# A histogram of destinations from one-hot arrays of 64 by 50 values in place of 128 by 25

### What is the reference?

```python
def _L0_gnn_ref(h, edge_src, edge_dst):
    n = h.shape[0]
    deg = jax.ops.segment_sum(jnp.ones((edge_dst.shape[0],), dtype=h.dtype), edge_dst, num_segments=n)
    deg = jnp.maximum(deg, 1.0)
    res = h
    tmp = h
    for i in range(N_LAYERS):
        tmp = _sage_mean_layer(tmp, edge_src, edge_dst, deg)
        res = res + tmp / (1.0 + i)
    return res
...
edge_index = jnp.stack([src, dst])
x = _layernorm(x + _L0_gnn_ref(x, src, dst), axis=-1)
x = _layernorm(x + _L1_gnn_ref(x, edge_index), axis=-1)
...
```

### Which lines change?

The low part now has 6 bits and the high part covers 50 half tiles. `hlo` has 25 x 64 values and `hhi` 25 x 50 for each chunk, and the histogram is a tile of 64 x 50. It is copied out of PSUM; two products with the identity put its even and its odd columns on partitions 0 to 63 and 64 to 127 of a second PSUM tile, and `cnt` is copied from that. `ident` and `halved` are fp32.

```diff
--- before.py
+++ after.py
@@ -25,6 +25,7 @@
 UPW = W // RB
 CAP = 64
 HIST_COLS = 25
+HALF = 64
 BLK = 32
 WIDE = 11
 NWINB = 3
@@ -297,8 +298,8 @@
                     dve.memset(ones[:], 1.0).then_inc(split, 1)
                     dve.wait_ge(loaded, 16)
 
-                    dve.tensor_scalar(dlo[:], dsts[:], P - 1, None, ALU.bitwise_and).then_inc(split, 1)
-                    dve.tensor_scalar(dhi[:], dsts[:], 7, None, ALU.arith_shift_right).then_inc(split, 1)
+                    dve.tensor_scalar(dlo[:], dsts[:], HALF - 1, None, ALU.bitwise_and).then_inc(split, 1)
+                    dve.tensor_scalar(dhi[:], dsts[:], 6, None, ALU.arith_shift_right).then_inc(split, 1)
                     dve.wait_ge(split, 3)
                     dve.tensor_copy(dlof[:], dlo[:]).then_inc(split, 1)
                     dve.tensor_copy(dhif[:], dhi[:]).then_inc(split, 1)
@@ -311,14 +312,17 @@
 
             next_stage()
             with ExitStack() as c1:
-                hlo = [sb(f"hlo{i}", [125, HIST_COLS, P], BF16, c1) for i in range(2)]
-                hhi = [sb(f"hhi{i}", [125, HIST_COLS, NTILE], BF16, c1) for i in range(2)]
+                hlo = [sb(f"hlo{i}", [125, HIST_COLS, HALF], BF16, c1) for i in range(2)]
+                hhi = [sb(f"hhi{i}", [125, HIST_COLS, 2 * NTILE], BF16, c1) for i in range(2)]
+                halved = sb("halved", [HALF, 2 * NTILE], F32, c1)
+                tile_ps = psum("tile_ps", [P, 512], c1)
                 zb = sb("zb", [P, P], BF16, c1)
                 count_ps = psum("count_ps", [P, 512], c1)
                 zeroed = sem("zeroed", c1)
                 hot = [sem(f"hot{i}", c1) for i in range(2)]
                 hot_used = [sem(f"hot_used{i}", c1) for i in range(2)]
-                counted, degrees = sem("counted", c1), sem("degrees", c1)
+                counted, degrees, kept_halves, joined_halves = (
+                    sem(n, c1) for n in ("counted", "degrees", "kept_halves", "joined_halves"))
                 halves = sem("halves", c1)
                 PAIRS = NCHUNK // 2
 
@@ -350,12 +354,12 @@
                     def _(dve):
                         def one_hots(b, cols):
                             dve.tensor_tensor(
-                                hlo[b][:], iol[0:125, :].unsqueeze(1).to_broadcast([125, HIST_COLS, P]),
-                                dlof[:, cols].unsqueeze(2).to_broadcast([125, HIST_COLS, P]), ALU.is_equal,
+                                hlo[b][:], iol[0:125, 0:HALF].unsqueeze(1).to_broadcast([125, HIST_COLS, HALF]),
+                                dlof[:, cols].unsqueeze(2).to_broadcast([125, HIST_COLS, HALF]), ALU.is_equal,
                             ).then_inc(hot[b], 1)
                             dve.tensor_tensor(
-                                hhi[b][:], iol[0:125, 0:NTILE].unsqueeze(1).to_broadcast([125, HIST_COLS, NTILE]),
-                                dhif[:, cols].unsqueeze(2).to_broadcast([125, HIST_COLS, NTILE]), ALU.is_equal,
+                                hhi[b][:], iol[0:125, 0:2 * NTILE].unsqueeze(1).to_broadcast([125, HIST_COLS, 2 * NTILE]),
+                                dhif[:, cols].unsqueeze(2).to_broadcast([125, HIST_COLS, 2 * NTILE]), ALU.is_equal,
                             ).then_inc(hot[b], 1)
 
                         dve.memset(zb[:], 0.0).then_inc(zeroed, 1)
@@ -366,13 +370,15 @@
                         dve.wait_ge(hot_used[0], PAIRS + 1)
                         one_hots(0, last_chunk())
                         dve.wait_ge(counted, 1)
-                        dve.tensor_copy(cnt[:], count_ps[:, 0:NTILE]).then_inc(degrees, 1)
+                        dve.tensor_copy(halved[:], count_ps[0:HALF, 0:2 * NTILE]).then_inc(kept_halves, 1)
+                        dve.wait_ge(joined_halves, 1)
+                        dve.tensor_copy(cnt[:], tile_ps[:, 0:NTILE]).then_inc(degrees, 1)
 
                     @block.tensor
                     def _(pe):
                         def products(b):
                             for j in range(HIST_COLS):
-                                mm = pe.matmul(count_ps[:, 0:NTILE], hlo[b][:, j, :], hhi[b][:, j, :],
+                                mm = pe.matmul(count_ps[0:HALF, 0:2 * NTILE], hlo[b][:, j, :], hhi[b][:, j, :],
                                                start=False, stop=False, skip_group_check=True)
                             return mm
 
@@ -387,6 +393,11 @@
                                 products(b).then_inc(hot_used[b], 1)
                         pe.wait_ge(hot[0], 2 * PAIRS + 2)
                         products(0).then_inc(counted, 1)
+                        pe.wait_ge(kept_halves, 1)
+                        for side in range(2):
+                            mm = pe.matmul(tile_ps[HALF * side:HALF * (side + 1), 0:NTILE], ident[0:HALF, 0:HALF],
+                                           halved[:, side:2 * NTILE:2], start=True, stop=True)
+                        mm.then_inc(joined_halves, 1)
 
 
             next_stage()
```

### What did one profiled run look like?

How to read it: one execution, slowest core, us unless ns; L and a number is a source line. 1 busy time by engine, 2 the same in 40 slices (tenths; PEclk the granted TensorE clock), 3 DMA queues, 4 the chain that set the end, 5 groups by cost and what they waited for, 6 DMA issues and landing times. The chain is left out here.

```text
span 2630.5 us, 25900 instructions
## 1 busy us (share of the span) xinstructions
PE 868.8 (33%) x4761; PEld 519.1 (20%) x4761; DVE 1722.9 (65%) x5884; ACT 596.5 (23%) x2043; POOL 1306.0 (50%) x1361
## 2 busy tenths in 40 slices
PE   1207887798920010111111320600012322232235
PEld 0103333465510010111111320300001211111114
DVE  7888889654631465656568788635566665666565
ACT  1332323100000344434345421111111111111002
POOL 2004111155025777777777510367577576776703
PEclk9857888899965555555555675855556666666667
DMA  1001121254522333333445630334445456554720
GB/s 41 0 9 64 63 77 63 80 201 141 188 49 48 86 82 81 88 89 89 89 86 93 117 92 0 125 106 117 102 124 165 136 149 127 179 162 131 137 68 25
DMA packets 212912, 254.56 MB, mean 97 GB/s; under 512 B 86865, under 2 KB 172184, under 8 KB 212748
## 3 DMA queue, kind: packets, MB, share of 16 engines
q0 software_dynamic: 45808, 85.38, 16.6%
q1 hardware_dynamic: 141372, 128.19, 16.1%
q10 hardware_dynamic: 25568, 39.33, 4.0%
HBM read 180.81 MB, written 72.01 MB: 96 GB/s over the span
## 5 line engine op out<-in xcount | busy, mean ns | idle before, releaser
L1429 POOL DMA_INDIRECT rank_rows<-m_tab,half_slots x492 | 533.4, 1084 | 234.8 <-issue 172.8
L1274 POOL DMA_INDIRECT pair<-t_tab,slot x492 | 508.6, 1034 | 236.0 <-issue 144.8
L747 PE MATMUL sum_ps<-split,adj 128*128 128x384 bf16 x1875 | 344.2, 349 | 24.4 <-issue 12.3
L1296 PE MATMUL acc<-wrow,ident 128*128 128x512 f32 x192 | 143.1, 837 | 621.8 <-DVEq L2275 621.8
L1443 PE MATMUL acc<-attr_rows,hot 128*32 128x128 f32 x1000 | 129.1, 369 | 633.4 <-ACT hot L1452 630.9
L1511 DVE TENSOR_TENSOR dot_prod<-rank_rows,X 128x640 f32<-128x640 f32 (+1 forms) x108 | 76.5, 762 | 261.7 <-DMA rank_rows<-m_tab,half_slots 230.5
L1443 PEld LDWEIGHTS acc<-attr_rows,hot 128*32 128x32 f32 x1000 | 106.8, 150 | 655.6 <-ACT hot L1452 637.2
L1465 ACT ACTIVATE dot_prod<-dot_prod 128x128 f32<-128x128 f32 x492 | 144.3, 294 | 382.5 <-DVE dot_prod L1511 382.5
L747 PEld LDWEIGHTS sum_ps<-split,adj 128*128 128x128 bf16 x1875 | 195.9, 105 | 169.8 <-issue 62.6
L1004 DVE TENSOR_SCALAR key_hot<-iota_k,edge_col 128x275 bf16<-128x275 f16 x600 | 181.9, 304 | 0.0
L1474 ACT ACTIVATE O<-O,ab 128x128 f32<-128x128 f32 x492 | 147.5, 387 | 117.8 <-DVEq L1594 117.8
(11 more groups left out here) (377 smaller groups left out, 2190.1 us busy)
## 6 DMA issues: line engine op xcount, KB each, us to landing
adj<-adj_tab SPq DMA_DIRECT2D x42, 800.0 KB, 4.3
attr_rows<-in_edge_attr_dram SPq DMA_DIRECT2D x100, 320.0 KB, 4.1
kept_rows<-keep ACTq DMA_DIRECT2D x50, 640.0 KB
kept<-kept_rows SPq DMA_DIRECT2D x48, 640.0 KB, 4.2
adj_tab<-adj SPq DMA_DIRECT2D x25, 800.0 KB, 3.5
rank_rows<-m_tab,half_slots POOLq DMA_INDIRECT x492, 2.8
pair<-t_tab,slot POOLq DMA_INDIRECT x492
kept_scores<-small ACTq DMA_DIRECT2D x50, 40.0 KB
```

The lines of the kernel that those rows point to most:

```text
L747: mm = pe.matmul(out, lhs[:, h, :], split[:, h].rearrange("p a d -> p (a d)"), start=h == 0, stop=h == NTILE - 1)
L1274: pool.indirect_dma_start(rows[q][:, k, :], None, table, bass.IndirectOffsetOnAxis(ap=slot[q][:, k:k + 1], axis=0)).then_inc(rows_in[q], 16)
L1296: pe.matmul(acc[:, 0:4 * P].rearrange("p (k d) -> p k d", k=4), ident[:], rows[:, 0:4, 0:D], start=start, stop=False, skip_group_check=True)
L1429: pool.indirect_dma_start(rows[q][:, k, :], None, m_tab, bass.IndirectOffsetOnAxis(ap=slot[q // 2][:, k // G, at_k:at_k + 1], axis=0)).the ...
```

### How long did it take before?

| | before |
|---|---|
| median of 3 runs | 2634.71 us (2632.91 to 2637.52) |
| profiled execution, its time | 2632.28 us |
| profiled execution, its span | 2630.5 us |
| histogram, first `hlo` to the copy of `cnt` | 20.12 to 103.30 us of the span |
| mean granted TensorE clock | 0.67 of full speed |
| busy: PE, DVE, ACT, POOL | 868.8, 1722.9, 596.5, 1306.0 us |

### What happened to the run time?

Change in run time: -0.65%.

The changed kernel takes 2617.99 us, the median of 4 runs (2616.16 to 2620.89), against 2635.59 us for the kernel before (2632.91 to 2637.52, 4 runs, one more than the table of before has). The ratio is 0.9935 with a 95% interval of 0.9918 to 0.9952: it is faster by about 0.65%, and the medians lie 17.6 us apart. The profiled execution took 2620.89 us, the slowest of the four, with a span of 2619.1 us and the same mean granted clock of 0.67.

The account below looks back on a forecast made before the run. The prediction took VectorE's writing of one-hot arrays to bound the histogram, on the path to the end. Saving 17.3 us less 1.3 us added gives 16 us; 2634.7 less 16 is 2618.7 us, range 2611 to 2626 us.

Parts of the forecast that it names:

- the later stages: Stages behind the histogram: they start earlier and should otherwise be the same.
- VectorE bounds the histogram: Histogram: VectorE writes arrays back to back, TensorE only follows; a chunk saves 1.02 us, 17 chunks save 17.3 us.
- The rate is the same for every width: VectorE's one-hot arrays: fixed part 0.15 us plus 1.04 ns an element; nothing says that shape changes the rate.
- The stage lies on the path to the end: Histogram: the next stage needs `cnt`, all later work the rank made from it; the whole 16 us gain passes on.
- What was added: Once, joining the histogram's halves: copy about 0.2 us, TensorE turn at most about 0.94 us, and handover; about 1.3 us together.
- What stays: GpSimd's two subtractions beside VectorE's arrays: they cost VectorE some 6 us each, as before.
- The way to a slower kernel: Stages behind: TensorE's clock rises two stretches later, up to 16 us each, about 2650 us; slower by over 0.2%: chance 0.03.

### Why was the prediction right?

The forecast was 2618.7 us and faster; measured were 2617.99 us and a ratio of 0.9935 (0.9918 to 0.9952). The gain was forecast at 16 us; the stage gave 15.87 us, and the medians lie 17.6 us apart, 1.7 us more than the stage explains. Two steps were not as forecast. The make-up of the added tail was wrong, and its sum came out within 0.1 us by luck. And the later stages were not otherwise the same: in the profiled execution the clock's levels fell elsewhere and cost 3.0 us in two places, which the medians do not show.

- **VectorE bounds the histogram, and its time goes by the elements it writes.** This is the main cause, and it is shown. A chunk had 25 x (128 + 25) = 3825 elements and has 25 x (64 + 50) = 2850. Forecast were 1.81 and 1.45 us for the two arrays, from a rate of 1.04 ns an element and a fixed part of 0.15 us; measured are 1.81 and 1.45 us. From the first array to the end of the last the stage took 82.24 us before (20.12 to 102.36) and takes 64.97 (19.52 to 84.49): 17.27 us less, against 17.3 forecast. With the elements put back (104 low values written where 64 are used) and everything else as changed, the kernel took 2633.85 us, and the kernel before 2634.58 us beside it. With a split of 32 by 100, 3300 elements a chunk, it took 2628.50 us, between the two.
- **The rate is the same for every width.** The forecast said that both old shapes run at one rate, but a fixed part and a rate worked out from two lengths fit any two lengths, so that was an assumption. It held: 0.98, 1.45, 1.81, 2.75, 2.85 and 3.48 us for 800, 1250, 1600, 2500, 2600 and 3200 elements lie on one line. The Trainium skill, page "VectorE: DVE Perf Modes", section "What auto-detection actually checks", asks a step of 1 or -1 in every 16-bit tensor for two results a cycle; the second operand here repeats each destination over the row, a step of 0. No run varied the step, so that it sets the rate is not shown. The page's section "The TRN2 errata" gives (N + 151) / 0.96 ns for an fp32 tensor_tensor; as an estimate for 1600 and 1250 elements that is 1.82 and 1.46 us, and the trace agrees, though these arrays are bf16.
- **The stage lies on the path to the end.** The forecast passed on the whole 16 us. The stage itself gave 15.87 us to the copy of `cnt`, and it began 0.60 us sooner, behind the load of the inputs. The medians of the changed kernel and the kernel before differ by 17.6 us. A variant of the changed kernel whose products load 128 weight columns, 0.3 us shorter in this stage, was 15.3 us below the kernel before. The 16 us lie between these. The runs of one kernel spread over 4 to 10 us, so the last 1 or 2 us of a single difference mean nothing.
- **What was added: the step that was put together wrongly.** Forecast was 1.3 us for joining the halves of the histogram: a copy, a turn over TensorE and its handover. Measured is 1.40 us more between the last array and `cnt`, but only 0.72 of it is the joining (86.11 to 87.01 us, where the one copy took 0.18). The other 0.68 is the last chunk's products, whose wait grew from 0.94 to 1.62 us. The forecast looked at the products' change from 25 to 50 moving columns, saw that they stay under a chunk's 3.1 us, and left out that the last group has nothing to hide behind; that narrower weights slow them it did not foresee either (25 products with 50 moving columns took 1.53 us with 64 weight columns and 1.22 us with 128). That the sum came out is luck: the joining was priced too high by nearly what the tail was missing.
- **What stays.** Two subtractions of GpSimd were forecast to cost VectorE about 6 us each, as before. They cost it 6.04 and 6.04 us, against 6.05 and 6.03 in the kernel before.
- **The way to a slower kernel came only in small.** The forecast feared that TensorE's clock would rise two stretches of 20 us later in the stages behind, at up to 16 us each, which would give about 2650 us. The levels did fall on other stretches (0.93 and then 0.75 where it had been 0.74 and then 0.91), and the forecast had called the later stages the same. The measured cost is of another size. In the last sums over neighbours the clock was 0.84 and 0.83 in two stretches of 10 us, where the variant with 128 weight columns, whose `cnt` was complete within 0.02 us of the same time, had 1.00 in both, and the changed kernel lost 1.68 and 1.33 us there.
- **What stays open.** The profiled execution of the changed kernel had gained 16.5 us at `cnt` and ended only 11.4 us ahead. Of the 5 us, 3 were gone by the end of the last sums over neighbours (13.5 us ahead), and the two stretches of lower clock account for 3.0 us; the variant was still 16.7 us ahead there. This is a difference between executions that start the same work at the same time, and nothing shows it to be a cost of the change. Why the clock fell just there is open, and so are the last 2 us, which the variant lost as well (from 16.7 to 14.3 us at the end).

### What carries over to other kernels?

- A one-hot pair for n bins costs the writing engine a + b elements for each item with a x b = n or more. By that count it is cheapest near a = b. Here 128 + 25 = 153 took 4.13 us a chunk, 64 + 50 = 114 took 3.11, 32 + 100 = 132 took 3.58. Putting the histogram back into its layout is paid once, 0.7 us here; the saving comes with every chunk.
- Look for the engine that has no idle time in brackets. The other one may take 80% longer for each group of products (0.84 to 1.53 us), and only the last group counts.
- Where a stage leads everything else and has no slack, its saving passes to the end; count it at the hand-over point in the trace, since two single executions differ by several us further on, here by 3.0 us from the granted clock alone.

### What did the runs show of the hardware?

- **A GpSimd subtraction and a VectorE comparison take turns.** A recorded subtraction of GpSimd lasts what is left of VectorE's instruction, and then 6.1 us in which the next one of VectorE stands still. Before: it starts at 24.00 us, VectorE's `hhi` (0.81 us from 23.53) ends at 24.34, and 0.34 + 6.10 = 6.44 us. After: it starts at 23.39 us, `hlo` ends at 24.45, and 1.06 + 6.09 = 7.15 us. The second one after starts at 33.52 us, `hhi` ends at 34.97, and 1.45 + 6.09 = 7.54 us. So the longer GpSimd instructions are no slower work, and the price for VectorE does not depend on which array is hit. The Trainium skill, page "SBUF — State Buffer", section "Who interferes with whom", says that a VectorE instruction with two SBUF inputs contends with a GpSimd instruction that reads SBUF, that the shared ports are an exclusive lock, and that the order of issue decides who blocks. The traces agree in both orders: GpSimd waits for the 0.34 to 1.45 us left of VectorE's instruction, and VectorE's next one then waits some 6.04 us.
- **Short products cost more with 64 weight columns than with 128.** The time of the 25 products of a chunk and the mean for one, a weight load and its matmul, all at a granted clock of 1.00:

| weight columns | moving columns | us for 25 | ns for one | kernel |
|---|---|---|---|---|
| 128 | 25 | 0.84 | 34 | before |
| 128 | 50 | 1.22 | 49 | weights of 128 columns |
| 64 | 50 | 1.53 | 61 | after |
| 32 | 100 | 2.27 | 91 | 32 by 100 |

Only the second and the third row differ in the weights alone; the last differs from them in both. VectorE's wait behind the last array (0.94, 1.32, 1.62, 2.36 us) follows the same order, so it does not hang on how the profile models a matmul's end. The Trainium skill, page "TensorE: Matmul & The Clock Gate", section "Weight-path perf modes", says that the fast weight load is on when the number of weights is 128 and the type is not fp32. The rows with 128 and 64 weight columns and 50 moving ones agree with it in direction, 49 against 61 ns; that the fast load is the cause is not shown, and what a load alone costs these runs don't separate.
